# The one-hot matrix of both edge loops: one operation of 500 columns, or four of 125 with the key as a number per partition

## The chip, the core and the metric

The kernel runs on one core of a Trainium2 chip. The metric is the device time of one execution in microseconds (us). The engines of the core work side by side and meet at semaphores: PE (matrix products), DVE (elementwise work on 128 partitions), ACT (activations and copies), POOL (here mostly the issuer of gathers from DRAM) and SP (issues transfers).

## What is computed

Two layers of a graph network run one after the other over the same 100000 edges of 3125 nodes. Each layer makes a message of every edge and adds it up at one end of the edge. Cut to what matters, the first layer is

```python
h = jax.nn.silu(edge_scalars @ (Wfc1 / sqrt(16)))
w = h @ (Wfc2 / sqrt(64))                      # four sets of weights of each edge
e0, e1 = f0[edge_src], f1[edge_src]            # node features, gathered
mid0 = w0 * e0 * sh0                           # messages
mid1 = w3 * jnp.einsum('eum,em->eu', e1, sh1) / sqrt(3)
mid2 = w1[:, :, None] * e0[:, :, None] * sh1[:, None, :]
mid3 = w2[:, :, None] * e1 * sh0[:, :, None]
s = jax.ops.segment_sum(v, edge_dst, num_segments=n)   # and the mean over cnt
```

and the second has the same shape with a cross product more, gathers at `dst`, and adds up at `src` (`segment_sum(tp, src, num_segments=N) / 32`). After each layer a linear step, gates, the sum with the input and a layer norm follow per node.

## The kernel before

Nodes are cut into 25 blocks of 125. The edges stand in the order of the end at which they are added up: first by `dst`, then, after a sort on the chip, by `src`. A piece is 256 edges of one block; a step is two pieces, so T = 4 tiles of 128 edges (one edge in each partition). Each loop has 208 steps (`NSTEP`).

The sum over edges is a matrix product. Of each tile DVE makes a one-hot matrix `hot` of 128 edges by 125 nodes, which has a 1 where the edge's node number within its block (`kl`) is the column's number (`iota`). PE multiplies `hot` with the messages `msg` (449 columns in the first loop, 480 in the second) into `pa`, and DVE adds `pa` to the block's place in `acc` (L1151).

In a step of either loop the work is shared so: SP or POOL brings the rows of the edges, POOL gathers with four indirect transfers (L549 in the first loop, L579 in the second, one per tile, by an index per partition), ACT scales the gathered rows (L868, L878) and runs the small network's activations, PE makes the weights `pw`, DVE makes the messages from `pw`, the gathered and the scaled rows, and makes `hot`. The order is written out by hand. Every DVE operation of a step counts up the semaphore `products`; PE's product with `hot` waits for all of them. POOL begins the gathers of a step when DVE is through with the step that used the same slot, four steps earlier in the first loop and eight in the second. On DVE the steps follow each other without a branch between them, eight to a turn of the loop.

On DVE a step of the first loop is, in order: `kl` (two operations of two columns, L1201, written into `gsh`), `tq` L1210, `ta` L1211, `msg` L1212, `hot` L1214, `msg` L1216, `msg` L1218, `acc` L1151, `msg` L1221, `acc` L1151. A step of the second loop: `kl` (L1201, twice), `td` L1232, `hot` L1234, `ta` L1237 and L1238, `msg` L1239, L1240 and L1242, `acc` L1151, `msg` L1245 and L1246, `acc` L1151. The operations L1211, L1214, L1218, L1234, L1237 and L1238 read two tensors that both lie in SBUF; the other products read `pw` or `pa`, which lie in PSUM, as one of theirs.

Of the kernel before, what the change touches and what calls it, by code (L numbers as in the profile page):

```python
# [8 lines left out]
ALU = mybir.AluOpType  # L9
# [7 lines left out]
BN = 125  # L17
# [6 lines left out]
T = 4  # L24
# [43 lines left out]
def gnn_kernel(nc, x, src, dst, edge_attr_16, edge_attr_3, edge_attr_4, edge_attr_64, node_vec1,  # L68
               Wfc1, Wfc2, Wsc0, Wsc1, Wl1_0, Wl1_1, Wl2_s, Wl2_v, Wa,
               W_skip0, W_skip1, W_nl0, W_nl1, W_fc1, W_fc2, W_out_s, W_out_v, out):  # L70
    with ExitStack() as ctx:
        def sb(name, shape, dt=F32):
            return ctx.enter_context(nc.sbuf_tensor(name, shape, dt))
# [16 lines left out]
        iota = sb("iota", [128, max(NPIECE)])  # L90
# [74 lines left out]
        hot = hot_all[:, :, 0:T * BN].rearrange("p b (t n) -> p b t n", t=T)  # L165
        kl = sb("kl", [128, T])
# [51 lines left out]
        kl_bulk = gall[:, 0:NSTEP[0] * T]  # L218
# [778 lines left out]
        def _(dve):  # L997
# [8 lines left out]
            tt, ts, stt, cp = nc.vector.tensor_tensor, nc.vector.tensor_scalar, nc.vector.scalar_tensor_tensor, nc.vector.tensor_copy  # L1006
# [31 lines left out]
            for q in range(8):  # L1038
                last = ts(pow2[:, q:q + 1], part[:, :], 0.5 ** q, 0.5 * 0.5 ** q - 0.5, ALU.mult, ALU.add)
# [31 lines left out]
            for k in range(2):  # L1071
                last = ts(nst[:, k:k + 1], tot[:, k:k + 1], 1.0 / PIECE[k],
                          (PIECE[k] - 1.0) / PIECE[k] - 0.5 + 0.5 / PIECE[k], ALU.mult, ALU.add)
# [3 lines left out]
            for k in range(2):  # L1077
                last = stt(wgt[:, k:k + 1], nst[:, k:k + 1], -float(PIECE[k]), tot[:, k:k + 1], ALU.mult, ALU.add)
# [4 lines left out]
            for k in range(2):  # L1083
                ts(totb[:, k, :], ones[0:NB, :], tot[:, k:k + 1], None, ALU.mult)
                last = ts(reach[k], iota[0:NB, 0:NPIECE[k]], cum[:, k:k + 1], None, ALU.is_ge)
# [49 lines left out]
            def edge_loop(k):  # L1135
                P = products[k]
# [22 lines left out]
                def body(s, u, turn):  # L1159
                    if is_step(s):  # L1160
                        b = u % 2
# [21 lines left out]
                        def wv(o):  # L1183
                            return Wt[:, :, o:o + V].unsqueeze(2).to_broadcast([128, T, 3, V])
# [4 lines left out]
                        def after(n):  # L1189
                            dve.wait_ge(P, base + n)  # L1190
# [8 lines left out]
                        for h in range(PARTS[k]):  # L1199
                            klh = kl_bulk[:, bass.ds(s * T + h * n, n)] if k == 0 else kl[:, h * n:h * n + n]  # L1200
                            last = ts(klh, key[:, h * n:h * n + n],  # L1201
                                      blk125[k][:, bass.ds(s * PARTS[k] + h, 1)], None, ALU.subtract)
# [4 lines left out]
                        if k == 0:  # L1207
# [3 lines left out]
                            tt(A4, Gv, shv, ALU.mult).then_inc(P, 1)  # L1211
                            tt(M[:, :, 0:S], Wt[:, :, 0:S], X0[:, :, 0:S], ALU.mult).then_inc(P, 1)  # L1212
                            after(1)
                            tt(hot[:, b, :, :], iota[:, 0:BN].unsqueeze(1).to_broadcast([128, T, BN]),  # L1214
                               kl_bulk[:, bass.ds(s * T, T)].unsqueeze(2).to_broadcast([128, T, BN]), ALU.is_equal).then_inc(P, 1)
                            tt(Mv[:, :, :, S:96], X0[:, :, S:F].rearrange("p t (m v) -> p t m v", m=3), wv(64), ALU.mult).then_inc(P, 1)  # L1216
                            after(2)
                            tt(Mv[:, :, :, 0:S], tqb, shs, ALU.mult).then_inc(P, 1)  # L1218
# [3 lines left out]
                        else:  # L1222
# [3 lines left out]
                            def comps(o, n):  # L1226
# [4 lines left out]
                            d = bass.AP(tensor=d.tensor, offset=d.offset, ap=[d.ap[0], d.ap[1], (1, V), (192, 3)])  # L1231
                            nc.vector.tensor_reduce(td[:, :, :], d, AX.X, ALU.add).then_inc(P, 1)  # L1232
                            after(1)
                            tt(hot[:, b, :, :], iota[:, 0:BN].unsqueeze(1).to_broadcast([128, T, BN]),  # L1234
                               kl[:, :].unsqueeze(2).to_broadcast([128, T, BN]), ALU.is_equal).then_inc(P, 1)

                            tt(A4[:, :, 0:2, :], comps(224, 2), comps(96, 2), ALU.subtract).then_inc(P, 1)  # L1237
                            tt(A4[:, :, 2:3, :], comps(128, 1), comps(384, 1), ALU.subtract).then_inc(P, 1)  # L1238
# [11 lines left out]
                    if is_step(s1):  # L1250
                        add(s1, (u + 1) % 2, (PARTS[k] - 1,))
                turns(dve, k, body, 1)
                dve.wait_ge(added[k], NPIECE[k])

# [200 lines left out]
```

## Time and profile before

| | us |
|---|---|
| median of 3 runs | 3232.05 (3221.82 to 3240.07) |
| the profiled execution, its own time | 3223.1 |
| its span, first to last instruction | 3221.4 |
| of it the first edge loop | about 1110 |
| of it the second edge loop | about 1115 |
| busy in the span: PE, DVE, ACT, POOL | 2687.6, 2605.1, 1717.7, 1721.2 |

A duration in the profile is that of one instruction from its start to its end. Neighbours on DVE overlap a little: the next one starts before the one in front has written its last column. So what an instruction takes from its engine is the distance from its start to the next one's start, which the rows in order of time give, and the durations add up to more than that. A bracket at a row's end is the idle time of the engine before it and what ended it.

### The profile page before, as it was taken

The page shows a single profiled execution, that of the slowest core. Times are in us where ns is not written, and L with a number is a line of the kernel's source. Part 1 is how long each engine was busy: PE and PEld are TensorE (multiplying, and loading weights), DVE is VectorE, ACT ScalarE, POOL GpSimd, SP SyncE. Part 2 cuts the span into 40 slices and gives each one's busy share as a digit, 9 for nine tenths or more (in the row PEclk, how much of TensorE's full clock was granted, in tenths as well). Part 3 has the DMA queues.
Part 4 walks back from the last instruction along what each step waited for, and adds up shares of the span by engine and source line. Part 5 has one row for each costly group of instructions (what it writes and reads, how often), then busy time and mean ns, then how long its engine had stood idle before and what let it go on. Part 6 is the DMA issues. An engine that isn't in the chain of part 4 may idle for free. (4 is left out here: it accounts for less than half of the span.)

```text
span 3221.4 us, 64746 instructions
## 1 busy us (share of the span) xinstructions
PE 2687.6 (83%) x11485; PEld 1596.9 (50%) x11485; DVE 2605.1 (81%) x6056; ACT 1717.7 (53%) x5201; POOL 1721.2 (53%) x1683
## 2 busy tenths in 40 slices
PE   0177888899898889888777775999999999999986
PEld 0054444445444444477556654444444444444446
DVE  3316999999999999843776761999999999999974
ACT  2133333333333333322333333888888888888864
POOL 0006777777777777601000002777777777777730
PEclk9999999999999999965899998999999999999995
DMA  9434566666666566700589886333333333333340
GB/s 321 151 93 81 98 97 98 98 98 98 96 100 95 100 98 98 80 16 0 158 218 222 223 224 171 88 88 87 88 88 87 89 88 87 88 89 87 88 41 25
DMA packets 625441, 349.79 MB, mean 109 GB/s; under 512 B 440783, under 2 KB 570478, under 8 KB 624229
## 3 DMA queue, kind: packets, MB, share of 16 engines
q0 software_dynamic: 80816, 191.51, 27.6%
q1 hardware_dynamic: 320094, 72.78, 13.4%
q10 hardware_dynamic: 224462, 84.67, 10.2%
q8 instruction: 32, 0.52, 0.1%
q14 instruction: 37, 0.30, 0.0%
HBM read 269.80 MB, written 138.18 MB: 127 GB/s over the span
## 5 line engine op out<-in xcount | busy, mean ns | idle before, releaser
L597 PE MATMUL pa<-msg,hot 128*125 128x449 f32 (+1 forms) x3328 | 1420.6, 571 | 183.5 <-DVE msg L1221 129.0
L549 POOL DMA_INDIRECT ring<-table,ring x832 | 849.1, 1021 | 504.9 <-DMA table<-xp 251.7
L597 PEld LDWEIGHTS pa<-msg,hot 128*125 128x125 f32 x3328 | 597.2, 189 | 827.6 <-issue 673.4
L868 ACT ACTIVATE gsh<-ring 128x160 f32<-128x160 f32 x832 | 287.8, 416 | 557.3 <-DMA ring<-table,ring 460.2
L1151 DVE TENSOR_TENSOR acc<-acc,pa 125x449 f32 (+1 forms) x832 | 545.2, 655 | 7.8 <-PE pa L597 7.3
L579 POOL DMA_INDIRECT ring<-rows,idx x416 | 427.3, 1027 | 189.5 <-issue 189.5
L579 POOL DMA_INDIRECT x_all<-rows,idx x416 | 427.3, 1027 | 126.7 <-issue 125.8
L597 PE MATMUL pw<-fc,hT 64*128 64x192 f32 (+1 forms) x3328 | 431.3, 358 | 0.0
L878 ACT ACTIVATE gsh<-x_all 128x160 f32<-128x160 f32 x1248 | 408.4, 420 | 0.1
L878 ACT ACTIVATE gsh<-ring 128x160 f32<-128x160 f32 x1248 | 408.4, 421 | 0.0
L597 PE MATMUL pw<-x_all,hot 125*128 x1664 | 330.0, 329 | 94.0 <-issue 83.2
L597 PEld LDWEIGHTS pw<-x_all,hot 125*128 125x128 f32 x1664 | 245.2, 195 | 176.8 <-issue 176.5
L597 PEld LDWEIGHTS pw<-fc,hT 64*128 64x128 f32 x3328 | 296.7, 188 | 70.7 <-DVE msg L1242 64.9
L961 ACT COPY msg<-pw 128x640 f32<-128x640 f32 x208 | 144.0, 693 | 273.0 <-PE pw L597 252.3
L597 PE MATMUL pz<-efT,fc 64*128 64x128 f32 (+1 forms) x1248 | 275.2, 328 | 1.4 <-ACT hT L861 1.4
L597 PEld LDWEIGHTS pz<-efT,fc 64*128 64x128 f32 (+1 forms) x1248 | 172.5, 190 | 94.6 <-issue 91.1
L562 POOL DMA_DIRECT2D perm<-gsh x1 | 0.6, 612 | 392.3 <-DVE gsh L1400 392.3
L1240 DVE TENSOR_TENSOR msg<-gsh,pw 128x768 f32<-128x768 f32 x208 | 205.8, 989 | 0.0
L1210 DVE TENSOR_TENSOR tq<-pw,ring 128x256 f32<-128x256 f32 x208 | 87.7, 422 | 144.8 <-ACT gsh L868 140.0
L1409 DVE TENSOR_SCALAR hot<-keyb,part 128x512 f32<-128x512 bf16 x208 | 100.8, 486 | 125.5 <-PE pw L597 73.4
L1218 DVE TENSOR_TENSOR msg<-tq,ring 128x768 f32<-128x768 f32 x208 | 198.2, 953 | 0.0
L1232 DVE TENSOR_REDUCE td<-gsh 128x128 f32<-128x384 f32 x208 | 131.5, 632 | 23.9 <-ACT gsh L878 23.6
(212 smaller groups left out, 3344.4 us busy)
## 6 DMA issues: line engine op xcount, KB each, us to landing
rows<-msg ACTq DMA_DIRECT2D x208, 320.0 KB, 4.8
keyb<-keyD SPq DMA_DIRECT2D x104, 256.0 KB, 4.4
ordE<-in_edge_attr POOLq DMA_DIRECT2D x10, 2500.0 KB, 48.6
rows<-ordE SPq DMA_DIRECT2D x208, 64.0 KB
rows<-ordE ACTq DMA_DIRECT2D x208, 64.0 KB
ring<-table,ring POOLq DMA_INDIRECT x832
ring<-ord SPq DMA_DIRECT2D x416, 16.0 KB
ring<-ordM SPq DMA_DIRECT2D x416, 10.0 KB
```

The costliest lines, as they stand in the source:

```text
L549: pool.indirect_dma_start(gath[:, u % SL, t * F:(t + 1) * F], None, table, bass.IndirectOffsetOnAxis(ap=src_t, axis=0)).then_inc(gathered[ ...
L579: pool.indirect_dma_start(gathered_rows(u)[:, t, :], None, rows1, bass.IndirectOffsetOnAxis(ap=idx[:, u, t:t + 1], axis=0)).then_inc(gathe ...
L597: return nc.tensor.matmul(o, l, r, start=start, stop=stop)
L868: last = nc.scalar.activation(x_sh0[:, b2, t, :], gath[:, u2 % SL, t * F:(t + 1) * F], ACT.Copy, scale=rowsM[:, u2, t * META:t * META + 1])
L878: last = nc.scalar.activation(gsh[:, b2, t, m * F:(m + 1) * F], G2[:, t, X1:ROW1], ACT.Copy, scale=G2[:, t, SH1 + m:SH1 + m + 1])
L961: nc.scalar.copy(xbuf[:, b, :, :], pw[:, s % 2, :, 0:F]).then_inc(x_out, 1)
L1151: tt(a, a, pa[0:BN, h if PARTS[k] == 2 else b, 0:mw], ALU.add).then_inc(added[k], 1)
L1210: tt(tq[:, :, :], Wt[:, :, 96:160], Gs, ALU.mult).then_inc(P, 1)
L1218: tt(Mv[:, :, :, 0:S], tqb, shs, ALU.mult).then_inc(P, 1)
L1232: nc.vector.tensor_reduce(td[:, :, :], d, AX.X, ALU.add).then_inc(P, 1)
L1240: tt(Mv[:, :, :, 0:S], X.rearrange("p t (m f) -> p t m f", m=3)[:, :, :, 0:S], Wt[:, :, S:2 * S].unsqueeze(2).to_broadcast([128, T, 3, S]) ...
L1409: ts(hot_all[:, b, :], keys_s, part[:, 0:1], None, ALU.is_equal).then_inc(hot_made, 1)
```

## The change

In both loops the one operation that compares 4 x 125 column numbers with 4 keys, the keys read as a second tensor that is repeated along the columns, becomes four operations of 125 columns, one for each tile. Each takes `iota` as its only tensor and the key of its tile as a number per partition. The last of the four counts up the semaphore, so that the counts stay the same.

```diff
@@ first loop
                             after(1)
-                            tt(hot[:, b, :, :], iota[:, 0:BN].unsqueeze(1).to_broadcast([128, T, BN]),
-                               kl_bulk[:, bass.ds(s * T, T)].unsqueeze(2).to_broadcast([128, T, BN]), ALU.is_equal).then_inc(P, 1)
+                            for t in range(T):
+                                last = ts(hot[:, b, t, :], iota[:, 0:BN], kl_bulk[:, bass.ds(s * T + t, 1)], None, ALU.is_equal)
+                            last.then_inc(P, 1)
@@ second loop
                             after(1)
-                            tt(hot[:, b, :, :], iota[:, 0:BN].unsqueeze(1).to_broadcast([128, T, BN]),
-                               kl[:, :].unsqueeze(2).to_broadcast([128, T, BN]), ALU.is_equal).then_inc(P, 1)
+                            for t in range(T):
+                                last = ts(hot[:, b, t, :], iota[:, 0:BN], kl[:, t:t + 1], None, ALU.is_equal)
+                            last.then_inc(P, 1)
```

`tt` is the operation on two tensors (TENSOR_TENSOR), `ts` that on one tensor and numbers (TENSOR_SCALAR). Nothing else in the program moves. DVE's queue in the body of the first loop, before (ISA and REGISTER_ALU are the queue's own work on addresses):

```order
L1212 TENSOR_TENSOR msg<-pw,gsh 128x4x64
L1190 REGISTER_ALU
L1214 TENSOR_TENSOR hot<-iota,gsh 128x500 [waits products0]
L1216 TENSOR_TENSOR msg<-gsh,pw 128x4x3x32
L1190 REGISTER_ALU
```

The same place after the change:

```order
L1212 TENSOR_TENSOR msg<-pw,gsh 128x4x64
L1190 REGISTER_ALU
L1215 TENSOR_SCALAR hot<-iota,gsh 128x125 [waits products0]
L1215 ISA
L1215 TENSOR_SCALAR hot<-iota,gsh 128x125 x2
L1215 ISA
L1215 TENSOR_SCALAR hot<-iota,gsh 128x125
L1217 TENSOR_TENSOR msg<-gsh,pw 128x4x3x32
```

One row became four with two of the queue's own between them, since the keys lie at an address that depends on the step; what stands around them is as it was (line numbers behind the change grow by one, and by two behind the second). DVE's queue in the body of the second loop, before:

```order
L1232 TENSOR_REDUCE td<-gsh 128x128 [waits scaled1,weighted1]
L1190 REGISTER_ALU
L1234 TENSOR_TENSOR hot<-iota,kl 128x500 [waits products1]
L1237 TENSOR_TENSOR ta<-gsh 128x4x64
L1238 TENSOR_TENSOR ta<-gsh 128x4x32
```

The same place after the change:

```order
L1233 TENSOR_REDUCE td<-gsh 128x128 [waits scaled1,weighted1]
L1190 REGISTER_ALU
L1236 TENSOR_SCALAR hot<-iota,kl 128x125 [waits products1]
L1236 TENSOR_SCALAR hot<-iota,kl 128x125 x3
L1239 TENSOR_TENSOR ta<-gsh 128x4x64
L1240 TENSOR_TENSOR ta<-gsh 128x4x32
```

Here the keys lie at a fixed address, and the four stand back to back.

## Rows read from the trace of the kernel before

**Rows 1.** Busy us of each engine in both loops: stretch, length, PE PEld DVE ACT POOL.

```profile
268.00:1378.00 1110.00, 980.15 (x4340) 542.47 (x4338) 1019.58 (x2276) 414.69 (x1443) 841.70 (x825) 0.99 0.64 96
2010.00:3125.00 1115.00, 1056.47 (x4131) 548.86 (x4132) 1105.51 (x2691) 987.08 (x3100) 837.55 (x814) 1.00 0.36 86
```

**Rows 2.** Both lines that make `hot`, counts and durations: ns min/median/max, first and last start.

```profile
L1214 DVE TENSOR_TENSOR hot<-iota,gsh x208: 660/670/735, 267.6 to 1377.6; 128x500 f32<-128x500 f32 x104
L1234 DVE TENSOR_TENSOR hot<-iota,kl x208: 666/717/747, 2009.6 to 3124.3; 128x500 f32<-128x500 f32 x104
```

**Rows 3.** DVE in order of time, one step of the second loop: start us, us, instruction.

```profile
2505.33 0.42 DVE L1201 TENSOR_SCALAR kl<-x_all,blk 128x2 f32<-128x2 int32 x2
2505.59 0.65 DVE L1232 TENSOR_REDUCE td<-gsh 128x128 f32<-128x384 f32 x1
2506.09 0.74 DVE L1234 TENSOR_TENSOR hot<-iota,kl 128x500 f32<-128x500 f32 x1
2506.68 0.48 DVE L1237 TENSOR_TENSOR ta<-gsh 128x256 f32<-128x256 f32 x1
2507.01 0.35 DVE L1238 TENSOR_TENSOR ta<-gsh 128x128 f32<-128x128 f32 x1
2507.21 0.48 DVE L1239 TENSOR_TENSOR msg<-pw,x_all 128x256 f32<-128x256 f32 x1
...
2510.66 0.42 DVE L1201 TENSOR_SCALAR kl<-x_all,blk 128x2 f32<-128x2 int32 x2
```

**Rows 4.** POOL in order of time, the same step.

```profile
2505.65 0.95 POOL L579 DMA_INDIRECT ring<-rows,idx  x1 [0.30 <-issue]
2506.90 1.28 POOL L579 DMA_INDIRECT ring<-rows,idx  x1 [0.30 <-issue]
```

**Rows 5.** DVE in order of time, a step of the first loop without idle time.

```profile
806.08 0.67 DVE L1214 TENSOR_TENSOR hot<-iota,gsh 128x500 f32<-128x500 f32 x1
806.66 0.55 DVE L1216 TENSOR_TENSOR msg<-gsh,pw 128x384 f32<-128x384 f32 x1
...
810.91 0.67 DVE L1214 TENSOR_TENSOR hot<-iota,gsh 128x500 f32<-128x500 f32 x1
```

**Rows 6.** POOL's groups in the first loop (268 to 1378): busy us, mean ns, idle before.

```profile
L549 POOL DMA_INDIRECT ring<-table,ring x825 | 842.4, 1021 | 251.4 <-issue 210.2 <-DVE msg L1221 40.5 <-DVE msg L1212 0.3
```

**Rows 7.** Waits in the first loop (268 to 1378): us in total, times, longest us.

```profile
ACT gsh L868 <- DMA ring<-table,ring: 455.3, 152, 6.2
...
DVE tq L1210 <- ACT gsh L868: 84.1, 86, 2.5
```

**Rows 8.** DVE in order of time, set-up: operations with and without a number per partition.

```profile
59.89 0.28 DVE L1034 TENSOR_SCALAR ring<-iota,part 128x128 f32<-128x128 f32 x1
60.09 0.28 DVE L1035 TENSOR_SCALAR ring<-iota,part 128x128 f32<-128x128 f32 x1
60.28 0.14 DVE L1036 TENSOR_SCALAR big<-part 25x1 f32<-25x1 f32 x1
60.35 0.20 DVE L1037 TENSOR_SCALAR ring<-part 25x128 f32<-25x128 f32 x1
60.48 0.20 DVE L1039 TENSOR_SCALAR pow<-part 128x1 f32<-128x1 f32 x2
```

**Rows 9.** DVE's groups by shape: busy us, mean ns of one.

```profile
L1332 DVE TENSOR_SCALAR st<-acc 125x1440 f32<-125x1440 f32 x2 | 2.1, 1044 | 0.0
```

**Rows 10.** Line L1201 over the whole span: ns min/median/max, first and last start.

```profile
L1201 DVE TENSOR_SCALAR gsh<-ring,blk x416: 213/224/484, 210.3 to 1374.5; 128x2 f32 x133, 128x2 f32<-128x2 f32 x6
```

**Rows 11.** All engines in order of time, first loop: two operations of L1201 during a gather.

```profile
393.46 0.95 POOL L549 DMA_INDIRECT ring<-table,ring  x1 [0.30 <-DVE msg L1221]
...
393.85 0.55 DVE L1201 TENSOR_SCALAR gsh<-ring,blk 128x2 f32 x2
```

**Rows 12.** All engines in order of time, between the loops: a DVE copy and POOL's memset.

```profile
1521.60 10.55 DVE L1323 COPY xp<-xn 125x800 f32<-125x800 f32 x1
1521.62 10.10 POOL L559 MEMSET acc<- 125x12000 f32 x1 [140.01 <-DVE xn L1276]
```

## The prediction

> **What bounds the kernel now.** I read the busy times of both loops first, then DVE and POOL in order of time within single steps, then the waits.
>
> The second loop is bound by DVE. DVE is busy 1105.51 of its 1115 us; PE stands at 1056.47 and POOL at 837.55 [rows 1]. In order of time a DVE step there begins at 2505.33 and the next at 2510.66, which is 5.33 us, and no row in it has a bracket, so DVE never waits [rows 3]. 208 steps [rows 2] of 5.33 us are 1109 us, the whole stretch. What an operation takes from DVE is read from start to start: `hot` starts at 2506.09 and L1237 at 2506.68, so 0.585 us (0.59 here, 0.58 in the first loop [rows 3, 5]), though its duration is 0.67 to 0.72 [rows 2].
>
> The first loop is bound by POOL. Its gathers are busy 842.4 us, and 251.4 us lie between them, the fixed 0.30 us of issue ahead of each [rows 4, 6]: 1094 of 1110 us. A DVE step without idle time takes 4.83 us there (`hot` at 806.08 and again at 810.91 [rows 5]), against 1110 / 208 = 5.34 us that a step has. DVE makes up the rest by waiting: 84.1 us for ACT's scaled rows, which waited 455.3 us for gathers [rows 7].
>
> **The price of the new operation.** The set-up has the same form: `iota` as the tensor, a number per partition, 128 columns. Three starts stand at 59.89, 60.09 and 60.28, so 0.195 us each [rows 8]. Behind them one column without such a number takes 0.07 (60.28 to 60.35), and 128 columns without it 0.13 (60.35 to 60.48). So a column costs 0.0005 us, the fixed part is 0.065, and the number per partition costs another 0.065. For 125 columns that is 0.193, and four are 0.774 us in place of 0.585: **+0.19 us of DVE per step**. A column costs half of what it did ((0.585 - 0.065) / 500 = 0.00104 before), but the fixed 0.13 is paid four times, 0.52 us.
>
> 125 is odd and 128 even. An odd count is seen in line L1332, 1440 columns in five rows, in 1044 ns [rows 9]. At 0.00104 a column it would be 1500; less some 0.14 of latency it is 0.00063 a column, the rate of a 3 to 2 split. So an odd count keeps the fast rate there, and I take it here (63 and 62 columns). The other end, 0.00104 a column, is a rival below.
>
> In the first loop the queue computes an address between the four, as it does between the two operations of L1201; those two take 0.26 together (2505.33 to 2505.59 [rows 3]), no more than an operation with its number costs in the set-up. I cost that at nothing. If it showed, the first loop has DVE idle time to cover it. The semaphore counts stay as they are, so no wait is added. What is queued on DVE behind `hot` (L1237 to L1246 and both `acc`) comes 0.19 later, and with it PE's product, which needs the last message, ACT's next scaling, and POOL's next slot.
>
> **The second loop, part by part.** DVE has no idle time to give, so the 0.19 is paid in full: 0.189 x 208 = **+39 us**. To that comes what POOL does to the four. The fast rate goes with a clash: a DVE copy that started beside POOL's memset of 10.10 us lasted 10.55 [rows 12]. The gathers do this in part: the two L1201 operations that fell into the middle of a gather took 0.55 us for both [rows 11], against 0.42 in an ordinary step of the second loop [rows 3], and the longest single one 0.484 against a median of 0.224 [rows 10], so 0.26 at most. A gather comes every 1.25 us (0.95 and 0.30 [rows 4]) and the four take 0.77, so about 0.62 gathers have their sensitive moment in them. But the two engines fall into step. The gather at 2506.90 took 1.28 in place of 0.95, since L1237 and L1238, which read two tensors from SBUF, ran as it started [rows 3, 4]; that stretch of 0.33 makes POOL's four gathers (4 x 1.25 = 5.00) as long as DVE's step. So the clash comes in nearly every step or in nearly none: between 0 and 0.26 x 208 = 54 us. I take **+17 us**, a third of the way, because most L1201 operations fall into gathers in the first loop and the median shows nothing [rows 10]. POOL itself has 5.52 - 5.00 us to spare.
>
> **The first loop, part by part.** 0.19 more makes DVE's step 5.02, still under 5.34; the 39 us fit into the 84.1 of waiting [rows 7]. What counts is POOL. Its gathers take 1.021 us on average and 0.95 undisturbed [rows 4, 6]: 825 x 0.071 = 59 us are lost to operations that read two SBUF tensors, L1211, `hot` and L1218. By length `hot` is about 30% of these; that part, up to 18 us, may go. On the other side the four may hold a gather in their turn, 0.62 gathers a step by half of 0.193: 12 us, and some steps in which DVE is late already push the next, as 122 of the 208 don't wait. From -18 to +20, I take **+5 us**.
>
> Sum: 39 + 17 + 5 = +61 on the profiled execution's own 3223.1 is 3284. The median of the runs, 3232.05, lies 9 above that execution; on it the sum is **3293 us**.
>
> **A rule weighed.** The rows put a fixed 0.13 us on each operation with a number per partition. The Trainium skill, in "VectorE: DVE Perf Modes", section "The TRN2 errata", gives 58 cycles plus the columns over the rate, at 0.96 GHz, for an operation from SBUF to SBUF; by an estimate from that, four of 125 columns at the double rate would take 0.50 us, and the change would gain 17 us in the second loop. The rows of the operations without the number agree with it (0.13 for 128 columns), those with the number don't (0.195), and the measurement decides.
>
> **The rivals.**
>
> *The clash in every step.* The gathers lock in where the four stand. 0.26 in each step of the second loop is 54 us; in the first, DVE's step becomes 4.83 + 0.19 + 0.26 = 5.28, close to POOL's 5.34, so some 20 us come there. 3232 + 39 + 54 + 20 = 3345. For it: rows 11, and that POOL is at work in 0.95 of each 1.25 us. Against it: the median of L1201.
>
> *No fast rate: the change isn't what it seems.* If 125 columns run at 0.00104 each, one takes 0.13 + 0.13 = 0.26, four 1.04, +0.455 a step. The second loop pays 95 us; the first has 4.83 + 0.455 = 5.29, still covered, and no clash. 3232 + 95 = 3327, less up to 18. Against it: rows 9.
>
> *Not slower: the number per partition is hidden.* If the number's 0.065 lay under the operation ahead where four follow each other from the same `iota`, four would take 0.52, and the second loop would gain 0.065 x 208 = 13 us; with up to 18 of freed gathers in the first loop, 3201 to 3219. It decides at 0.146 us an operation (0.585 / 4). Against it: L1034 and L1035 follow each other just so and take 0.195 [rows 8].
>
> *POOL holds the four for whole gathers.* If each operation of the four had to find the 0.30 between two gathers [rows 4], only one (0.19) would fit in each, and the four would last some 3 x 1.25 + 0.19 = 3.9 us, 3.4 more per step: +700 us in the second loop and, over the 0.5 that DVE idles in the first, about +600 there. Some 4500. For it: the copy that waited out a memset [rows 12]. The Trainium skill, in "SBUF — State Buffer", section "Who interferes with whom", has this as its rule: in a two-port mode whichever of VectorE and GpSimd issues first has the shared ports for the whole instruction. The memset's rows agree with that; those of L1201, 0.22 in the middle of gathers, don't.
>
> **How the numbers follow.** The forecast, fast rate with few clashes, has 62%, its own range 3253 (39 and -18) to 3320. The clash in every step has 20%, no fast rate 12%, not slower 4%, whole gathers 2%. The range for 8 in 10 leaves out the not slower and whole-gather cases and the upper part of the clash: 3256 to 3342. A measurement of this kernel can tell about 0.5%, 16 us. Slower by more than that takes the forecast and three of the rivals, less the lowest edge of the forecast: 94%. Within it: 4%. Faster: 2%.
>
> **What would show it.** The four in order of time about 0.19 apart, and DVE's step in the second loop 5.52 to 5.6 without brackets: right. 0.26 apart: no fast rate. Distances that vary with the place of a gather: the clash. In the first loop POOL's gathers still end to end with 0.30 between, DVE's wait for ACT down from 84 to about 45 us, and the mean gather no longer than 1.02. A second loop that grows by less than 30 us, or a first loop that grows by more than 25, would make the prediction wrong; so would brackets on DVE in the second loop, as then another engine had taken over.

## The result, and the profile after

| | us | against the kernel before |
|---|---|---|
| before, median of 4 runs | 3232.78 (3221.82 to 3240.07) | |
| after, median of 4 runs | 3557.26 (3555.18 to 3563.11) | ratio 1.0999 [1.0979, 1.1020] |
| forecast | 3293 (3256 to 3342) | about 1.019 |

The change costs 10%, some 325 us, five times the 61 that were forecast and far outside the range. The profiled execution after took 3555.83 us, 332.7 more than the one before.

First the two loops, from the first start of `hot` to the last. Each row has the stretch, its length, the busy us of PE, PEld, DVE, ACT and POOL, the granted clock of PE, the DMA share and GB/s (before: [rows 1]).

```profile
265.90:1506.20 1240.30, 1016.55 (x4340) 559.43 (x4340) 1054.66 (x2902) 431.39 (x1443) 818.49 (x825) 0.93 0.59 87
2142.50:3457.30 1314.80, 1114.59 (x4132) 573.59 (x4133) 1159.21 (x3316) 995.17 (x3102) 828.44 (x815) 0.93 0.32 74
```

The first loop grew by 130 us and the second by 200. But DVE is busy only 35 and 54 us longer, POOL not at all. Now no engine is busy for the whole of either loop: DVE, which filled the second to 99%, leaves 156 us of it idle.

The new operation itself (before: [rows 2]; ns min/median/max):

```profile
L1215 DVE TENSOR_SCALAR hot<-iota,gsh x832: 265/278/491, 265.9 to 1505.8; 128x125 f32<-128x125 f32 x167
L1236 DVE TENSOR_SCALAR hot<-iota,kl x832: 265/278/501, 2142.5 to 3457.0; 128x125 f32<-128x125 f32 x167
```

DVE in order of time, one step of the second loop after the change (before: [rows 3]):

```profile
2508.00 0.35 DVE L1201 TENSOR_SCALAR kl<-ring,blk 128x2 f32<-128x2 int32 x2
2508.26 0.58 DVE L1233 TENSOR_REDUCE td<-gsh 128x128 f32<-128x384 f32 x1
2508.76 0.86 DVE L1236 TENSOR_SCALAR hot<-iota,kl 128x125 f32<-128x125 f32 x4
2509.53 0.41 DVE L1239 TENSOR_TENSOR ta<-gsh 128x256 f32<-128x256 f32 x1
...
2513.52 0.35 DVE L1201 TENSOR_SCALAR kl<-x_all,blk 128x2 f32<-128x2 int32 x2
```

The four take 2509.53 - 2508.76 = 0.77 us (0.774 was forecast) and the step 5.52 (5.52 was forecast), without a bracket. This step is as the prediction has it, and it isn't a lucky one: the median step of this loop is 5.54 (5.34 before). Most of the 200 us are not in the steps.

They are between them. DVE in order of time, first loop, around the end of a turn of eight steps:

```profile
920.46 0.35 DVE L1201 TENSOR_SCALAR gsh<-ring,blk 128x2 f32 x2
...
921.85 0.86 DVE L1215 TENSOR_SCALAR hot<-iota,gsh 128x125 f32<-128x125 f32 x4
922.63 0.54 DVE L1217 TENSOR_TENSOR msg<-gsh,pw 128x384 f32<-128x384 f32 x1
...
924.96 0.61 DVE L1151 TENSOR_TENSOR acc<-acc,pa 125x449 f32 x1
931.93 0.41 DVE L1201 TENSOR_SCALAR gsh<-ring,blk 128x2 f32 x2 [6.36 <-issue]
932.38 0.42 DVE L1210 TENSOR_TENSOR tq<-pw,ring 128x256 f32<-128x256 f32 x1
```

Behind the last `acc` of the turn DVE does nothing for 6.36 us, and no engine is named for it: "issue" is time in which the engine waited for nothing that the profile shows. The waits say how often (engine, line, what it waited for: us in total, times, longest). In the first loop after the change (before: [rows 7]):

```profile
POOL ring L549 <- DVE gsh L1201: 161.0, 43, 10.9
DVE gsh L1201 <- issue: 154.7, 24, 10.9
...
ACT gsh L868 <- DMA ring<-table,ring: 62.2, 27, 5.1
...
DVE tq L1210 <- ACT gsh L868: 5.5, 7, 1.7
```

And in the second:

```profile
ACT gsh L878 <- DVE msg L1248: 252.5, 173, 16.1
...
DVE kl L1201 <- issue: 66.3, 24, 7.8
DVE td L1233 <- PE pw L597: 53.8, 45, 2.4
```

DVE idles with "issue" 24 times in each loop. Of the 26 turns of eight steps the first stands ahead of the loop's code and 25 are run by it, with 24 jumps back: each of them stalls. The other engines wait for DVE afterwards (POOL 161.0 us, ACT 252.5), where before ACT waited 455.3 us for gathers; in the second loop they come out of the stall late themselves, and DVE then waits 53.8 us for PE's weights.

What DVE waits for at the jump is seen in a row of the profile's list of DMA queues, that of the queue that brings instructions (packets, MB, share). Before:

```profile
q14 instruction: 37, 0.30, 0.0%
```

After:

```profile
q14 instruction: 279, 2.28, 0.2%
```

242 packets more, with 1.98 MB: 8.2 kB each, and 242 / (2 x 24) = 5 for each jump back. In the trace's records of this queue the five of the turn above have 8192 bytes each and start at 919.13, 926.48, 930.01, 932.45 and 950.99; the second and third lie in DVE's idle time (from 925.57, the end of `acc`, to 931.93). So **the code of the loop is brought from memory again in every turn, and DVE stands still at the jump meanwhile**. In the kernel before it stays on the engine: from jump to jump no packet starts there, but for one in the last turn of the second loop.

### The profile page after: what moved, and what is told of

It is laid out like the page before. It is cut to its first block and busy times, and to the rows that moved or that the text cites. A ratio compares the mean times of both kernels' runs of the same rounds, so it can differ in the third digit from the quotient of the medians.

```text
span 3554.1 us, 66394 instructions
## 1 busy us (share of the span) xinstructions
PE 2781.9 (78%) x11485; PEld 1639.0 (46%) x11485; DVE 2692.2 (76%) x7304; ACT 1742.4 (49%) x5201; POOL 1688.0 (47%) x1683
## 5 line engine op out<-in xcount | busy, mean ns | idle before, releaser
L597 PE MATMUL pa<-msg,hot 128*125 128x449 f32 (+1 forms) x3328 | 1521.0, 603 | 428.1 <-DVE msg L1222 226.0
L597 PEld LDWEIGHTS pa<-msg,hot 128*125 128x125 f32 x3328 | 636.8, 202 | 1123.3 <-issue 593.4
L549 POOL DMA_INDIRECT ring<-table,ring x832 | 825.5, 992 | 661.6 <-DMA table<-xp 250.1
L1151 DVE TENSOR_TENSOR acc<-acc,pa 125x449 f32 (+1 forms) x832 | 524.1, 630 | 40.2 <-PE pa L597 40.0
L851 ACT COPY efT<-pz 64x128 f32<-64x128 f32 x208 | 53.7, 258 | 452.9 <-PE pz L668 435.0
L1242 DVE TENSOR_TENSOR msg<-gsh,pw 128x768 f32<-128x768 f32 x208 | 196.2, 943 | 0.0
L1201 DVE TENSOR_SCALAR gsh<-ring,blk 128x2 f32 (+1 forms) x416 | 77.6, 231 | 154.9 <-issue 154.7
```

The lines of the kernel that those rows point to most:

```text
L549: pool.indirect_dma_start(gath[:, u % SL, t * F:(t + 1) * F], None, table, bass.IndirectOffsetOnAxis(ap=src_t, axis=0)).then_inc(gathered[ ...
L597: return nc.tensor.matmul(o, l, r, start=start, stop=stop)
L1151: tt(a, a, pa[0:BN, h if PARTS[k] == 2 else b, 0:mw], ALU.add).then_inc(added[k], 1)
L1201: last = ts(klh, key[:, h * n:h * n + n], blk125[k][:, bass.ds(s * PARTS[k] + h, 1)], None, ALU.subtract)
L1242: tt(Mv[:, :, :, 0:S], X.rearrange("p t (m f) -> p t m f", m=3)[:, :, :, 0:S], Wt[:, :, S:2 * S].unsqueeze(2).to_broadcast([128, T, 3, S]) ...
```

## The experiments

The question after the two traces: is it the code's length, its place, or something that the four operations do? And what are they worth without the stall? Two theories of the code: *length* (theory L: 300 or 308 rows to a turn are too many, 268 and 276 are not) and *place* (theory P: what counts is how the turn's code lies against fixed blocks of the program). An idle row below is a semaphore count that nobody waits for (`dve.sem_inc(passed[2], 1)`); rows are counted in DVE's queue from the start of the program. Each run's time is compared with that of the kernel before on the same chip, its loops with those of the trace above; "loop" is the time from the first to the last `hot`.

**e1: the change, with 50 idle rows ahead of the first loop.**

```diff
+            for _ in range(50):
+                dve.sem_inc(passed[2], 1)
             dve.wait_ge(s_ident, 16 * 2)
```

> The changed kernel with 50 idle queue instructions on DVE ahead of the first loop, during a wait, so that both loops' code lies 50 instructions further on; what is computed is the same. Theory P (place): the idle time of 6 us at each turn of the first loop and the idle times in the second come from code that has to be brought again at the jump back, because the turn's code (308 and 300 instructions) lies across one code block of 128 more than stay at hand; moved by 50 it lies across three blocks and the idle times go. First loop about 1110 us, second 1150 to 1165, the whole 3270 to 3310. Theory L (length): a turn of 300 or more is too long wherever it lies; then 3557. Theory F (the four operations clash with POOL's gathers): nothing changes, 3557.

Measured: 3216.57 us, ratio **0.9970** [0.9952, 0.9987]. 50 rows that do nothing, executed once, take the ratio from 1.0999 to 0.9970, some 333 us (the two medians differ by 340.7, those of the kernel before beside them are 3232.78 and 3225.29). The instruction queue has 39 packets. The two loops:

```profile
266.20:1333.10 1066.90, 973.19 (x4339) 539.77 (x4340) 1051.60 (x2900) 424.20 (x1443) 797.55 (x825) 1.00 0.66 100
1969.40:3115.60 1146.20, 1053.22 (x4131) 548.33 (x4132) 1145.76 (x3315) 987.97 (x3102) 842.42 (x815) 1.00 0.36 84
```

The turns are as long as before the padding (308 and 300 rows), so length isn't it. The granted clock of PE, 0.93 in the loops that stall, is at 1.00 again without the stalls. And the first loop is 43 us *shorter* than in the kernel before, which no step of the prediction has, nor the expectation of this run, which was too high by as much.

**e2: the kernel before, with idle rows so that the code of both loops has the length and the place of the change.**

```diff
                                kl_bulk[:, bass.ds(s * T, T)].unsqueeze(2).to_broadcast([128, T, BN]), ALU.is_equal).then_inc(P, 1)
+                            for _ in range(3 if isinstance(s, int) else 5):
+                                dve.sem_inc(passed[2], 1)
...
                                kl[:, :].unsqueeze(2).to_broadcast([128, T, BN]), ALU.is_equal).then_inc(P, 1)
+                            for _ in range(3):
+                                dve.sem_inc(passed[2], 1)
```

> The kernel before, with its one operation on two tensors, and behind it five idle queue instructions on DVE in each step of the first loop and three in each of the second, so that the code of both turns has the length (308 and 300) and the place of the changed kernel. Theories P and L: idle time of some 6 us at each of the 24 jumps back of the first loop and a like loss in the second, 3450 to 3530 in all. Theory F: the instructions cost next to nothing, 3232 to 3245.

Measured: 3464.25 us, ratio 1.0734 [1.0707, 1.0760]; loops 1202.1 and 1260.1; 278 packets of instructions. The old operation, and DVE idles at the same 24 jumps:

```profile
DVE gsh L1201 <- issue: 139.3, 24, 7.4
DVE kl L1201 <- issue: 64.6, 24, 8.4
```

So the stall is the code's alone; the four operations aren't needed for it.

**e3: the kernel before with idle rows outside the loops only (31 ahead of the first, 63 between).**

```diff
+            for _ in range(31):
+                dve.sem_inc(passed[2], 1)
...
             edge_loop(0)
+            for _ in range(63):
+                dve.sem_inc(passed[2], 1)
```

> The kernel before with 31 idle queue instructions on DVE ahead of the first loop and 63 between the loops; no step is changed and the turns keep their 268 and 276 instructions, but each then lies across four code blocks in place of three. Theory P: idle time at each jump back in both loops, 3430 to 3550. Theories L and F: 3232 to 3240, the idle instructions alone.

Measured: 3393.52 us, ratio 1.0509 [1.0484, 1.0533]; loops 1116.2 and 1270.2. Only the second stalls, where both had been expected to; 158 packets, 121 more than before, which is 24 x 5 once:

```profile
DVE kl L1201 <- issue: 127.6, 24, 17.6
```

A turn of 276 rows, unchanged, stalls when it is moved. That ends theory L. My first estimate of where the blocks end was wrong as well.

**e4: the four operations in the first loop alone, 50 idle rows.**

```diff
-                            tt(hot[:, b, :, :], iota[:, 0:BN].unsqueeze(1).to_broadcast([128, T, BN]),
-                               kl_bulk[:, bass.ds(s * T, T)].unsqueeze(2).to_broadcast([128, T, BN]), ALU.is_equal).then_inc(P, 1)
+                            for t in range(T):
+                                last = ts(hot[:, b, t, :], iota[:, 0:BN], kl_bulk[:, bass.ds(s * T + t, 1)], None, ALU.is_equal)
+                            last.then_inc(P, 1)
...
+            for _ in range(50):
+                dve.sem_inc(passed[2], 1)
```

> The four operations in the first loop alone, the second loop as before, and 50 idle queue instructions ahead of the first loop, so that both turns (308 and 276) lie across three code blocks. Theory P: the second loop 1115 us as before, the first 1085 to 1115, as one operation fewer holds up POOL's gathers: 3205 to 3235. Theory L: the first loop keeps its 130 us of loss, about 3360. Theory F: about 3360 too.

Measured: 3187.79 us, ratio **0.9883** [0.9860, 0.9907], again below what was expected; loops 1067.5 and 1114.2; 38 packets. The gain of 43 us belongs to the first loop and the cost of 31.5 (1146.2 - 1114.7) to the second.

**Why the first loop gains** was open then. Three theories: *H*, an operation with a number per partition lets gathers start where one with two SBUF tensors holds them; *S*, one long operation on two tensors was cut into short ones; *R*, a DVE step that is longer keeps DVE and POOL in step. POOL's four gathers need 4 x 1.25 = 5.00 us when nothing lengthens them [rows 4]; DVE's step was 4.84 before and is 5.04 with the four.

**e5: four operations of 125 columns on two tensors, first loop, 50 idle rows.**

```diff
-                            tt(hot[:, b, :, :], iota[:, 0:BN].unsqueeze(1).to_broadcast([128, T, BN]),
-                               kl_bulk[:, bass.ds(s * T, T)].unsqueeze(2).to_broadcast([128, T, BN]), ALU.is_equal).then_inc(P, 1)
+                            for t in range(T):
+                                last = tt(hot[:, b, t, :], iota[:, 0:BN], kl_bulk[:, bass.ds(s * T + t, 1)].to_broadcast([128, BN]), ALU.is_equal)
+                            last.then_inc(P, 1)
```

> In the first loop four operations of 125 columns as in the change, but each still on two tensors (the key repeated along the columns), so that each reads two tensors from SBUF; second loop as before, the code placed as in the run with the four in the first loop alone. DVE's step becomes about 5.03 us, as with the four. Theory H (the one operation held POOL's gathers, and the numbers per partition don't): the gain of the first loop goes, 1100 us or more, 3220 to 3240 in all. Theory R (a DVE step of 5.03 is just longer than POOL's four gathers, 5.0, so that the two fall into step at a place where no gather is held; what makes it longer is no matter): first loop about 1067, 3185 to 3195.

Measured: 3189.92 us, ratio 0.9893 [0.9870, 0.9915]; first loop 1067.3, step 5.05. The same gain without any number per partition: theory H falls. It also prices the two forms at 125 columns: both steps are within 0.01 us of each other, so the number per partition buys nothing here.

**e6: the kernel before, with a fill of 150 columns behind `hot` in the first loop.**

```diff
+        spare = sb("spare", [128, 150])
...
+                            nc.vector.memset(spare[:, :], 0.0)
```

> The kernel before with one more DVE operation in each step of the first loop that does nothing for the result (a memset of 150 columns of an unused tile, behind the one-hot operation, 0.19 us of DVE); the one-hot operations are as before. Theory R: more DVE work in the first loop makes it shorter, 1067 us in place of 1110, 3185 to 3200. Theory H: 1110 or a little more, 3225 to 3245.

Measured: 3295.67 us, ratio 1.0205 [1.0173, 1.0238]; first loop 1177.2. It was to separate R from S and didn't: the fill moved the code, the first loop stalls at 24 jumps (157 packets), and the fill lengthened the step by 0.105 us only.

**e7: two operations of 125 with the number and one of 250 on two tensors, first loop, 50 idle rows.**

```diff
+                            for t in range(2):
+                                ts(hot[:, b, t, :], iota[:, 0:BN], kl_bulk[:, bass.ds(s * T + t, 1)], None, ALU.is_equal)
+                            tt(hot[:, b, 2:4, :], iota[:, 0:BN].unsqueeze(1).to_broadcast([128, 2, BN]),
+                               kl_bulk[:, bass.ds(s * T + 2, 2)].unsqueeze(2).to_broadcast([128, 2, BN]), ALU.is_equal).then_inc(P, 1)
```

> In the first loop two tiles with the key as a number per partition and the other two in one operation on two tensors; second loop as before. DVE's step is 4.84 - 0.585 + 2 x 0.194 + 0.325 = 4.97 us, just under the 5.0 of POOL's four gathers. Theory R: the two don't fall into step, gathers are held here and there, first loop 1070 to 1105, slower than with all four. Theory H: half of the hold is gone, 1060 to 1085.

Measured: 3324.72 us, ratio 1.0305 [1.0276, 1.0334]. The second loop, not edited, stalls by its place (1264.9 us), which hides that the first is the shortest so far: 1059.1 us at a step of 4.97. So the gain doesn't need a step above POOL's 5.00, as I had put it for R.

**e8: the kernel before with 38 idle rows.**

```diff
+            for _ in range(38):
+                dve.sem_inc(passed[2], 1)
```

> The kernel before with 38 idle queue instructions on DVE ahead of the first loop and none between the loops. In the run with 31 and 63 the second loop lost 155 us and the first nothing, so the boundary lies a few instructions further on than I had placed it. Theory P: with 38 the first loop's 268 instructions lie across four blocks and the second's 276 across three: first loop 1220 to 1250, second 1115, 3340 to 3370. Theory L: 3225 to 3240.

Measured: 3226.24 us, ratio 1.0000 [0.9985, 1.0016]; no stall in either loop, though my estimate of the blocks put one in the first. With this miss I took a rule that fits the twenty loops of before, after and e1 to e8: **blocks of 128 rows, with borders at rows 64, 192, 320 and so on; a turn stalls if its rows reach the end of a third block or go beyond it.** The rows of each loop, counted from the start of DVE's queue:

| kernel | first loop: start, rows, end | stalls | second loop: start, rows, end | stalls |
|---|---|---|---|---|
| before | 292 + 268 = 560 | no | 1761 + 276 = 2037 | no |
| after, e2 | 316 + 308 = 624 | yes | 1849 + 300 = 2149 | yes |
| e1 | 366 + 308 = 674 | no | 1899 + 300 = 2199 | no |
| e3 | 323 + 268 = 591 | no | 1855 + 276 = 2131 | yes |
| e4, e5 | 366 + 308 = 674 | no | 1875 + 276 = 2151 | no |
| e6 | 300 + 276 = 576 | yes | 1777 + 276 = 2053 | no |
| e7 | 358 + 292 = 650 | no | 1851 + 276 = 2127 | yes |
| e8 | 330 + 268 = 598 | no | 1799 + 276 = 2075 | no |
| e9 | 340 + 276 = 616 | no | 1817 + 276 = 2093 | no |
| e10 | 328 + 292 = 620 | no | 1821 + 276 = 2097 | no |
| e11 | 340 + 284 = 624 | no | 1825 + 276 = 2101 | no |
| e12 | 312 + 268 = 580 | yes | 1781 + 276 = 2057 | no |

The kernel before starts at 292, between the borders 192 and 320, and ends at 560, in the third block (448 to 576). The change ends at 624, in a fourth. e3's second loop has one single row ahead of the border at 1856 and stalls. The last four lines were forecast by the rule before they ran.

The places alone leave a rival that wasn't tried: blocks of 256 rows, with borders at 64, 320, 576 and so on, and a stall where a turn reaches into a third. It names the same 8 of the 28 loops. The packets tell the two apart. In the turn above DVE comes to row 448 at 949.45 and to row 576 at 965.96, and packets start at 950.99 and 967.08. In each of the eight stalled loops five packets start per turn: three or four of them soon after the jump, the others one by one behind the borders of 128 rows that DVE passes later, with a median between 0.1 and 1.8 us. Rows 448 and 1984 are such borders and aren't borders of the longer blocks. Five packets would be the turn's blocks and what lies behind them; but a packet's address isn't in the trace, so that is not shown.

**e9: the fill again, 300 columns, placed by 40 idle rows.**

```diff
+        spare = sb("spare", [128, 300])
...
+                            nc.vector.memset(spare[:, :], 0.0)
...
+            for _ in range(40):
+                dve.sem_inc(passed[2], 1)
```

> The kernel before, with an operation behind the one-hot of the first loop that fills 300 columns of a spare tile and reads nothing; 40 idle rows ahead of the loop keep the code of both loops in three blocks. From the run with 150 columns (0.105 us) it makes DVE's step of the first loop about 0.2 us longer, 5.0 to 5.05. Theory R (a DVE step about as long as POOL's four gathers lets both run in step): first loop about 1067 us, as with the four operations, the kernel about 3185. Theory S (the gain comes from cutting the one long operation on two tensors, so that a gather that waits for it waits less): nothing is cut here, so the first loop is 1105 to 1120 and the kernel 3225 to 3240. Second loop 1115 by both, and no idle DVE time at the jumps back by the theory of places.

Measured: 3210.75 us against 3246.80 on this chip, ratio 0.9882 [0.9850, 0.9914]; first loop 1079.7 us at a step of 5.10, second 1116.2, no stall. Work that is of no use makes the first loop 30 us shorter, and nothing is cut: theory S isn't needed for a gain, R stands, though the loop was expected at 1067. What is missing is the step: (5.10 - 5.04) x 208 = 12 us.

**e10: the three operations of e7, placed by 20 idle rows.** The edit is that of e7, with this in place of its 50:

```diff
+            for _ in range(20):
+                dve.sem_inc(passed[2], 1)
```

> Two operations of 125 columns with the number and one of 250 on two tensors in the first loop, the second loop as before; 20 idle rows ahead of the first loop put both loops where, by the theory of places, each has its code in three blocks. By that theory: first loop 1059 us as when it was run with the second loop out of place, second loop 1115, the kernel about 3180, faster than all others. If places have nothing to do with it, the second loop is at 1265 again and the kernel about 3325.

Measured: 3189.52 us, ratio **0.9807** [0.9771, 0.9843], the lowest ratio of all; loops 1059.4 and 1117.2, 37 packets. It beats both kernels, the one before by 1.9%.

**e11: one operation of 125 with the number, one of 375 on two tensors, 40 idle rows.**

```diff
+                            ts(hot[:, b, 0, :], iota[:, 0:BN], kl_bulk[:, bass.ds(s * T, 1)], None, ALU.is_equal)
+                            tt(hot[:, b, 1:4, :], iota[:, 0:BN].unsqueeze(1).to_broadcast([128, 3, BN]),
+                               kl_bulk[:, bass.ds(s * T + 1, 3)].unsqueeze(2).to_broadcast([128, 3, BN]), ALU.is_equal).then_inc(P, 1)
...
+            for _ in range(40):
+                dve.sem_inc(passed[2], 1)
```

> One operation of 125 columns with the number and one of 375 on two tensors in the first loop, the second loop as before, 40 idle rows ahead. DVE's step of the first loop is about 4.90 us (4.83 + 0.19 + 0.455 - 0.585). Theory R (length of the step): 4.90 lies below the 4.97 at which the gain was still whole, so part or nothing of it is left, first loop 1075 to 1115. Theory S (cutting the long operation): the longest piece is still 0.455 against 0.585, a small gain, 1090 to 1110. Second loop 1115, no idle DVE time at the jumps back.

Measured: 3221.98 us, ratio 0.9927 [0.9902, 0.9953]; first loop 1090.2 us at a step of 4.90, where R gave 1075 to 1115 and S 1090 to 1110; it doesn't tell the two apart, but shows where R's gain begins: 20 of the 51 us are there at 4.90, all at 4.97.

**e12: the kernel before with 20 idle rows and nothing else.**

```diff
+            for _ in range(20):
+                dve.sem_inc(passed[2], 1)
```

> The kernel before with 20 idle rows of DVE's queue ahead of the first loop and nothing else. By the theory of places (a turn's code that reaches into a fourth block of 128 rows is fetched anew at each jump back) the first loop, 268 rows from row 312, now reaches into a fourth, 4 rows too far: DVE idles at each of its 24 jumps back, first loop 1200 to 1250, the second (276 rows from 1781) as before at 1115; the kernel 3325 to 3365, some 3 to 4% slower. If only the length of the code counts, or if small shifts of place do nothing, it takes 3225 to 3240.

Measured: 3350.15 us, ratio 1.0309 [1.0271, 1.0347]; first loop 1222.0, second 1116.4. The page and the waits:

```profile
q14 instruction: 157, 1.29, 0.1%
```

```profile
DVE gsh L1201 <- issue: 88.7, 24, 5.0
```

Four rows too far cost 3%, in a kernel whose loops are the ones before, row for row.

**What R looks like in the rows.** POOL and DVE in order of time in the first loop of the kernel before:

```profile
712.19 1.79 POOL L549 DMA_INDIRECT ring<-table,ring  x1 [0.30 <-issue]
712.20 0.96 DVE L1218 TENSOR_TENSOR msg<-tq,ring 128x768 f32<-128x768 f32 x1
...
715.53 1.02 POOL L549 DMA_INDIRECT ring<-table,ring  x1 [0.30 <-issue]
```

The same in e4:

```profile
700.90 0.94 POOL L549 DMA_INDIRECT ring<-table,ring  x1 [0.30 <-DVE msg L1222]
702.14 0.99 POOL L549 DMA_INDIRECT ring<-table,ring  x1 [0.30 <-issue]
703.43 0.95 POOL L549 DMA_INDIRECT ring<-table,ring  x1 [0.30 <-issue]
703.82 0.94 DVE L1219 TENSOR_TENSOR msg<-tq,ring 128x768 f32<-128x768 f32 x1
704.69 0.95 POOL L549 DMA_INDIRECT ring<-table,ring  x1 [0.31 <-issue]
705.94 0.95 POOL L549 DMA_INDIRECT ring<-table,ring  x1 [0.30 <-DVE msg L1222]
```

A gather that begins together with L1218, the longest operation on two SBUF tensors, lasts 1.79 us in place of 0.95: it waits out most of the 0.96. One that begins as it ends (704.69) loses nothing. In e4 the gathers begin at the same place of each step (700.90 and 705.94 are 5.04 apart, DVE's step); in the kernel before DVE is faster than POOL, runs ahead, waits, and the places drift through each other. Counted in the traces, with the kernels in the order of their DVE step:

| kernel | DVE step, us | first loop, us | mean gather, us | gathers over 1.1 us, of 832 |
|---|---|---|---|---|
| before | 4.84 | 1110.0 | 1.021 | 99 |
| e11 | 4.90 | 1090.2 | 0.994 | 75 |
| e10 | 4.97 | 1059.4 | 0.955 | 17 |
| e1, e4 | 5.04 | 1067.0, 1067.5 | 0.967, 0.968 | 33, 32 |
| e5 | 5.05 | 1067.3 | 0.967 | 28 |
| e9 | 5.10 | 1079.7 | 0.980 | 33 |

The gather group in e10, over the whole span (busy us, mean ns):

```profile
L549 POOL DMA_INDIRECT ring<-table,ring x832 | 794.8, 955 | 509.7 <-DMA table<-xp 256.4 <-issue 217.0 <-DVE msg L1223 35.7
```

POOL doesn't wait for DVE in any of these kernels: of some 824 gaps between gathers in the loop none is over 0.33 us, but for one in e9, and the mean is 0.305. So the loop is its gathers: 824 x (mean + 0.305) and 17 to 21 us beside them (before: 1093 + 17, e10: 1038 + 21, e4: 1049 + 19, e9: 1059 + 21). What differs is how long gathers are held. Undisturbed ones of 0.946 would take 1031 us, so the kernel before loses 62 to holds. Put down to the DVE operation that ran as the gather began, they are 38 for L1218, 13 for L1211 and 11 for `hot`.

The rows of e4 show how the two keep in step: in most steps one gather starts under L1211 and is held by a little (702.14: 0.99 us). In e4 that is 184 gathers, by 0.04 in the median; in e5 it is 201, by 0.05, and in e9 194, by 0.09. Four undisturbed gathers take 4 x (0.946 + 0.305) = 5.00, so these holds are about what DVE's step is longer: POOL is slowed to DVE's pace, and from 5.04 on a longer step lengthens the loop (e4: 208 x 5.04 = 1048 + 19, e9: 1061 + 19). In e10 the step of 4.97 is under 5.00, such holds are rare (26), and POOL sets the pace. Why the gathers stay clear of L1218 there, and do so less at 4.90, wasn't tried.

## Why the prediction was wrong

The difference of 325 us, by its parts, from the lengths of the loops:

| part | forecast | measured | from |
|---|---|---|---|
| second loop, four operations | +39 | +31.5 | e1 against before, 1146.2 - 1114.7 |
| second loop, clash with gathers | +17 | none | e1: the four take 0.776 in the median step, all 208 steps 1 us more than that |
| first loop | +5 (-18 to +20) | -43.0 | e1 against before, 1067.0 - 1110.0 |
| first loop, code brought again | not in the sum | +172.9 | after against e1, 1239.9 - 1067.0 |
| second loop, code brought again | not in the sum | +168.2 | after against e1, 1314.4 - 1146.2 |

The measured parts sum to 329.6, and the profiled executions differ by 332.7.

**The step that failed** is the one on the queue's own work. It was said of the address work between the four that "I cost that at nothing", and nothing in the prediction costs the further rows of code at all. As engine time the former holds: in the first loop the four take 922.63 - 921.85 = 0.78 us with the address work between them. But five rows a step (three operations, two of address work) make the turn of the first loop 8 x 5 = 40 rows longer, the second's 24, and move both by 24 and 88 rows. By the loops of e1 that place costs 341 us; by e2 it costs 239 without the change (3464.25 against 3225.29). No rival had it either, and the bounds taken from rows of operations couldn't: all rows read were of what runs, none of how it gets to the engine. "Nothing else in the program moves", as the section on the change has it, was true of the order and false of the addresses.

**The price of the four was right**: 0.77 us against 0.774, 0.19 us more in each step, paid in full where DVE is the bound. Over the loop it measured 31.5 and not 39. In the second loop of the kernel before, DVE had a little idle time after all, which a slower step covers; its row in the waits of that loop:

```profile
DVE td L1232 <- ACT gsh L878: 9.2, 8, 1.8
```

Within the loop of e1 0.3 us of them are left. So the prediction's "DVE never waits" held for the step that it read and not for the loop. The odd count of columns runs at the fast rate: two columns with a number per partition last 224 ns in the median [rows 10] and 125 last 278, so a column adds 0.00044 us.

**The clash was mis-sized**: 17 us were taken of 0 to 54, and it is next to nothing. Single operations of the four last up to 0.50 us, but the four together take 0.776 us in e1's median step of the second loop, and over all steps some 1 us more than 208 times that. So the rivals "the clash in every step", "no fast rate" and "POOL holds the four for whole gathers" all fall by the same rows. For the last the Trainium skill was named, in "SBUF — State Buffer", section "Who interferes with whom", with the rule that whoever issues first in a two-port mode has the shared ports for the whole instruction; here 832 operations of this form ran in each loop, in which POOL is at a gather for 0.95 of each 1.25 us, with a median of 0.278, and the measurement decides.

**The first loop was mis-sized, and with the wrong sign.** The gain of up to 18 us was read as the share of `hot` in the 59 us that gathers lose; it is 43, since most of the loss goes (mean 1.021 to 0.967: 0.054 x 825 = 45 of 62 us), not only what starts under `hot`, which is 11. The cause isn't the form of the operation (e5) but DVE's step (e9, e10). The prediction noted that the engines "fall into step" in the second loop, with 5.00 for POOL, and had the new step of 5.02 for the first, but didn't put the two side by side; it counted DVE's waiting as cover, and not as the sign of an engine that runs ahead and holds up the one that bounds.

**The rival "not slower"** gave 3201 to 3219, and e1 took 3217. That is no support for it: its cause was that the number per partition costs nothing, and it costs what the set-up's rows say [rows 8].

**What was to show it wrong** did: a first loop that grows by more than 25 us, and idle time on DVE in the second. The prediction read such brackets ahead as another engine's taking over. They say "issue" (66.3 us in the second loop) or name PE (53.8), and the waits for PE go with the stall in e1, so none had.

## What to carry to other kernels

Where a loop is written out to a few hundred instructions an engine, an edit that adds rows, in the loop or anywhere ahead of it, can push its code over a limit and cost more than the edit is about; so compare the instruction queue's packets and the "issue" idle time at the jump back of both kernels before anything is said of the edit, and shift the code by some idle rows to tell the two apart. And where the operations of one engine hold up another's, slack on the one that isn't the bound may be what costs the other time: making the step of the faster engine about as long as the slower one's took 30 to 51 us off this loop, with useless work (e9) as with other forms of the operation.

## What the runs showed of the hardware

- A turn of 268 to 308 DVE rows stays on the engine or is brought anew at each jump back, by its place alone. It stalls in 8 of the 28 loops run, and those are the ones that the blocks of 128 rows name. From jump to jump a stalled loop brings five packets, and those that don't come at the jump itself follow borders 128 rows apart by 0.1 to 1.8 us in the median; one that doesn't stall brings none, but for one packet in the last turn of the second loop. Over the run these are 120 or 121 packets of 8192 bytes more (e3, e12: 158 and 157 against 37); 8192 bytes over 128 rows are 64 a row. The limit of three blocks is a fit to these 28 loops.
- The price of a jump that stalls, from the loops' lengths: 172.9 / 24 = 7.2 us in the first loop and 168.2 / 24 = 7.0 in the second with the change; with the old operation 3.8 and 4.7 in the first (e2, e12: (1222.0 - 1110.0) / 24), where DVE's waiting may cover a part, and 6.1 to 6.5 in the second (e2, e7, e3: (1270.2 - 1114.7) / 24). DVE's own idle time with "issue" is 2.7 to 6.4 of that. In the second loop with the change DVE's waits for PE's weights (53.8 us) come on top, in the first POOL's for DVE (161.0) and gathers that are busy 21 us longer than in e1 (818.49 against 797.55). What the fall of PE's granted clock to 0.93 adds wasn't tried by itself.
- The Trainium skill, in "Runtime: NRT & Kernel Launch", section "Instruction fetch mechanics", says that a taken branch whose target lies outside the window that the engine holds has to wait until it is fetched. The trace agrees: 6.36 us of idle time between the last row of a turn and the first of the next, and the packets. The section gives 16 KiB as the block of a refill; the packets here are of 8192 bytes and follow borders that lie 128 rows apart, and the measurement decides.
- A gather that starts with or under an operation on two SBUF tensors is held, by most of that operation's length at the longest (1.79 us in place of 0.95 at 712.19, beside 0.96 of L1218). Four operations of 125 columns from one tensor and a number lose next to nothing to gathers that run beside them: 0.776 us in e1's median step of the second loop, and some 1 us more over all 208.
- A fill of 150 columns behind `hot` adds 0.105 us to DVE's step, and one of 300 columns 0.26.
